# Three of the residual's four block loads issued ahead of v's turn through DRAM

**Profile.** The page is one execution under the profiler, slowest core; times in us unless marked ns, Lnnn a source line. Parts: engine busy times, 40 slices in busy tenths (PEclk is TensorE's granted clock), DMA queues, the critical chain, the costliest instruction groups (busy, mean ns, idle before and its releaser), DMA issues.

```text
span 1849.5 us, 25241 instructions; the slowest of 8 cores (1810.4 to 1849.5 us)
## 1 busy us (share of the span) xinstructions
PE 1547.6 (84%) x8674; PEld 752.9 (41%) x8832; DVE 774.8 (42%) x1283; ACT 579.2 (31%) x1107; POOL 215.8 (12%) x351
## 2 busy tenths in 40 slices
PE   0687777777767767629999999999999999999998
PEld 0243334333434333314444444444444444444443
DVE  4566566656665646431241332321422313223212
ACT  1465455455545544321111111211121212112110
POOL 1000303030303030330010000100100100001000
PEclk9898889888988879759999999999999999999999
DMA  9575667665756654963020120120110301201101
GB/s 201 99 126 60 172 101 186 89 171 96 176 93 161 75 151 91 312 245 119 13 91 34 35 102 1 58 80 1 69 69 23 113 1 47 91 1 57 57 1 57
DMA packets 114731, 172.26 MB, mean 93 GB/s; under 512 B 71056, under 2 KB 72208, under 8 KB 112912
## 3 DMA queue, kind: packets, MB, share of 16 engines
q1 hardware_dynamic: 105328, 129.21, 25.6%
q0 software_dynamic: 9280, 41.42, 11.7%
HBM read 144.93 MB, written 60.82 MB: 111 GB/s over the span
## 4 chain that ended last, share of the span: by engine, by line
PE 66%; SPq 9%; DVE 7%; DMA 6%; issue 5%; ACT 3%; POOL 2%; another core or an unknown queue 0%; DVEq 0%; ACTq 0%; POOLq 0%
PE ps L616 18%; PE ps L624 18%; PE ps L602 18%; SPq L222 7%; PE ps L435 4%; DMA arena<-x 4%; PE ps L414 2%; DMA v_d<-arena 2%; POOL arena L341 1%; DVE arena L830 1%; SPq L252 1%; ACT arena L679 1%; PE ps L476 1%; PE ps L426 1%; DVE stat L789 1%
## 5 line engine op out<-in xcount | busy, mean ns | idle before, releaser
L616 PE MATMUL ps<-arena 128*128 128x512 bf16 x1504 | 361.4, 380 | 2.9 <-DVE arena L948 1.1
L624 PE MATMUL ps<-arena 128*128 128x512 bf16 x1504 | 360.2, 379 | 1.7
L975 DVE SCALAR_TENSOR_TENSOR arena<-ps,arena 128x512 bf16<-128x512 f32 x192 | 132.6, 691 | 499.0 <-PE ps L624 499.0
L602 PE MATMUL ps<-arena 128*128 128x512 bf16 x1504 | 332.3, 379 | 1.7
L772 ACT ACTIVATE arena<-ps 128x512 bf16<-128x512 f32 x192 | 114.5, 596 | 506.9 <-PE ps L616 506.9
L321 POOL TENSOR_TENSOR stat<-stat,mhalf 128x1 f32<-128x1 f32 x128 | 70.9, 554 | 1407.2 <-DVE stat L795 1406.5
L616 PEld LDWEIGHTS ps<-arena 128*128 128x128 bf16 x1536 | 150.5, 98 | 183.3 <-issue 3.0
L624 PEld LDWEIGHTS ps<-arena 128*128 128x128 bf16 x1536 | 150.4, 98 | 181.8 <-issue 1.0
L602 PEld LDWEIGHTS ps<-arena 128*128 128x128 bf16 x1536 | 149.4, 98 | 176.3
L515 PE MATMUL ps<-arena 128*128 128x512 bf16 x496 | 144.4, 423 | 42.6 <-DVE arena L852 41.8
L679 ACT ACTIVATE arena<-ps,ngmax 128x128 bf16<-128x128 f32 x512 | 141.0, 394 | 60.9 <-DVE ngmax L835 60.6
(11 more groups left out here) (63 smaller groups left out, 1408.2 us busy)
## 6 DMA issues: line engine op xcount, KB each, us to landing
arena<-x SPq DMA_DIRECT2D x64, 512.0 KB, 6.8
arena<-x_d SPq DMA_DIRECT2D x64, 512.0 KB, 4.9
x_d<-arena POOLq DMA_DIRECT2D x32, 512.0 KB, 4.0
y<-arena SPq DMA_DIRECT2D x32, 512.0 KB, 2.6
arena<-arena SPq DMA_DIRECT2D x16, 512.0 KB, 20.0
v_d<-arena SPq DMA_DIRECT2D x8, 1024.0 KB, 4.4
arena<-v_d SPq DMA_DIRECT2D x128, 64.0 KB
arena<-wg_b SPq DMA_DIRECT2D x3, 2048.0 KB, 20.4
```

The source lines that it names most:

```text
L602: mm = e.matmul(ps[:, b, :], hb[:, k, s * 128:(s + 1) * 128], wd[:, k, half * 512:(half + 1) * 512], start=(k == 0), stop=(k == 23))
L616: mm = e.matmul(ps[:, m % 2, :], wg[:, k, m * 128:(m + 1) * 128], xT2[:, k, :], start=(k == 0), stop=(k == 7))
L624: mm = e.matmul(ps[:, 2 + m % 2, :], wu[:, k, m * 128:(m + 1) * 128], xT2[:, k, :], start=(k == 0), stop=(k == 7))
L975: e.scalar_tensor_tensor(hb[:, m, :], ps[:, 2 + m % 2, :], QSCALE, hb[:, m, :], ALU.mult, ALU.mult).then_inc(v_h, 1)
```

**Timings so far.**

- time, median of 3 runs (lowest, highest): 1857.5 us (1856.18, 1860.36)
- the profiled execution's own time: 1851.02 us
- span of the slowest core (core 2): 1849.5 us
- spans of the 8 cores: 1810.4 to 1849.5 us
- PE busy, share of the span: 1547.6 us, 84%
- DVE, ACT, POOL busy: 774.8, 579.2, 215.8 us
- from 900 us on: PE busy, granted clock: 935.88 of 949 us, 1.00
- five windows of 97 us in stage 1, 140 to 625 us: PE busy: 65.75 to 70.59 us each
- chain that ended last: PE, SP's issuing, DMA: 66%, 9%, 6%

**Task.**

```python
# attention, on layernorm(x)
q = (x @ Wq + bq).reshape(B, T, 16, 64)
k, v = split((x @ Wdown + bdown) @ Wup + bup)      # latent of 256, 16 heads of 64
att = softmax(einsum('bthd,btgd->bthg', q, k) / 8) # 16 x 16 for each token
out = einsum('bthg,btgd->bthd', att, v).reshape(B, T, 1024) @ Wout + bout
# the layer
x = x + layernorm(attention(layernorm(x)))
x = x + layernorm(ffn(layernorm(x)))   # silu(gate) * up, hidden 3072, int weights / 127
```

**Patch.** In each tile from the second on, SP issues the loads of blocks 0, 1 and 2 of the tile before into `xr` ahead of `turn_v(t)`, and that of block 3 behind it. Before, all four stood behind it. The loads of the last tile, the waits, the buffers and the other engines' programs are the same.

```diff
             for t in range(TILES):
+                if t > 0:
+                    for s in range(3):
+                        load_xr(t - 1, s)
                 turn_v(t)
                 if t > 0:
-                    for s in range(SUB):
-                        load_xr(t - 1, s)
+                    load_xr(t - 1, 3)
                 if t == TILES - 1:
```

**Effect.** The kernel now needs 2.9% less time.

| | before | after |
|---|---|---|
| time, median (lowest to highest), 4 runs each | 1858.29 us (1856.18 to 1860.36) | 1805.47 us (1803.24 to 1853.53) |
| ratio of the times | | 0.9712, 95% interval 0.9693 to 0.9731 |
| the profiled execution's own time | 1851.02 us | 1804.68 us |
| spans of the 8 cores | 1810.4 to 1849.5 us | 1797.5 to 1803.1 us |

What follows compares the result with a forecast made beforehand. In stage 1's score steps PE was held not by itself but by late x loads: some 71 us gained, perhaps 5 more, less 14, net about 62; 1857.5 - 62 gives 1795.5, predicted as 1796 us, range 1778 to 1822.

Steps and rivals of the forecast that it cites:

- That x's load is late because it stands behind the 16 issues: Stage 1, SP: v's store starts at 617.90 us, 16 loads follow, the first xr load comes only at 644.50, landing 8.19 later.
- That block 0's lateness stops TensorE through the root, the norm and the exponentials: Stage 1: POOL's late block 0 sum delays block 1's root, then ACT's norm before the exponentials; PE stands still 12.08 us.
- That SyncE finds no wait in front of the read-backs, and that block 3 has time: Slots of blocks 0 to 2 were stored long before, so SP should not wait before v's turn; block 3's sum is last.
- The way to slower, that x's loads hold up v: Three loads queue ahead of v's transfers, costing 3 us in each of seven tiles: 1878 us; slower by over 0.2%: 0.03.
- the main term: PE's idle time ahead of the score steps, 85.6 us in all, less small waits, leaves some 71 us to gain.
- small waits: PE's waits with other causes, expected to stay: 1.14 + 0.90 us in the tile shown, about 14 us in seven tiles.
- The second way to the same size, GpSimd's wait for x: POOL's wait for the loads, 86.1 us over eight tiles, seven of them touched, gives 75 us.
- The allowance for the next block's root behind the sum, 14 us: Block 1's root still stands behind block 0's sum, 2.35 us plus its store's issue; 2 us a tile left, 14 in all.
- That TensorE runs slowly behind each stall: PE resumes slowly after the stall, 0.58 against 0.38 us for the same matmul, perhaps 5 us more gain in all.

**Why the prediction was right, and which of its sizes were off.**

The main cause of the gain is that SyncE's issuing of v's 16 read-backs stood between v's store and the load of x that GpSimd needed first. In the tile with the longest stall that load went out 26.6 us behind v's store and landed 34.8 us behind it; in the changed kernel the sum that uses it starts 23.5 us behind the store. Until the load had landed GpSimd did not make the next block's root, ScalarE's norm with that root stood in front of the next exponentials, and TensorE stopped for 4.1 to 12.1 us in each of seven tiles. With the loads in front, GpSimd's wait for x on core 2 fell from 86.1 to 16.9 us and the kernel from 1858.29 to 1805.47 us.

- **That x's load is late because it stands behind the 16 issues: right, and shown.** With x's loads put at the start of the turn, behind v's store but ahead of the read-backs, the kernel took 1801.59 us. With x's loads left behind the turn and half of the read-backs left out, it took 1800.31 us; in the changed kernel the same omission left 1798.06 us. The cost needs both the order and the length of the turn. Whether an issue is long for its own sake or for the bytes behind it, no run tells.
- **That block 0's lateness stops TensorE through the root, the norm and the exponentials: right.** With block 0's load alone in front of the read-backs the kernel took 1814.26 us (one execution), and TensorE's wait ahead of the score steps was as small as with all three, 31.9 against 32.2 us, though block 1's sum waited 8.41 us for its x in one tile.
- **That SyncE finds no wait in front of the read-backs, and that block 3 has time: right.** The three loads went out in 1.59 us. Block 3's load, behind the read-backs, waits in SyncE for its slot's store, from 605.10 to 612.40 us in one tile, and no other engine waits for it. The Trainium skill says in "DMA: Bandwidth & Descriptors", section "Anatomy of one DMA — SWDGE (gpsimd) path", that a semaphore wait happens on the issuing sequencer before dispatch, not in the DMA engines; the trace agrees in that SyncE issues nothing in such a wait: in an earlier tile its read-backs ended at 171.47 us, block 3's load went out at 181.90 us, and the next four loads of its program at 182.36 us.
- **The way to slower, that x's loads hold up v: it did not come.** In the changed kernel the read-backs started 4.5 us behind v's store, and 4.9 us before. Where the three loads stood right behind v's store they started 7.2 us behind it, and the kernel still took 1801.59 us.
- **The size: 62 us were forecast and 52.8 came.** The step that failed is the main term: TensorE's idle time ahead of the score steps, 85.6 us in all, less 14 us of small waits was taken as some 71 us to be won. That idle time holds the first tile too, which has score steps but no residual: 13.4 us on core 2, and 13.7 us still after the change. By tile the stalls were 8.8, 4.1, 7.4, 6.2, 7.3, 12.1 and 10.8 us, 56.7 us in all; the prediction had looked at the tile with the longest. The second way to the same size, GpSimd's wait for x, priced at 75 us over seven tiles, did not catch it: the wait was 78.7 us there, but without it the sums still wait for ScalarE's norm, 22.0 us in the same seven tiles, which leaves 56.7 us.
- **The allowance for the next block's root behind the sum, 14 us, was about right in size.** The small waits ahead of the score steps grew by 3.0 us in the seven tiles (15.3 to 18.3), and the idle time ahead of the next tile's transposes by 7.2 us (54.6 to 61.8), 10.2 us together. That the root is what these wait for is not shown.
- **That TensorE runs slowly behind each stall: right, but worth more than the 5 us forecast.** Between the v stores of tiles 1 and 7 core 2 gained 46.7 us (556.6 to 509.9). The waits ahead of score steps gave 43.4 of it and those ahead of transposes took 7.6 back, which leaves some 11 us, an estimate by difference, for matmuls that ran faster. The granted clock of that stretch rose from 0.87 to 0.90 in the mean, and the matmuls of the projection took 423 ns in the mean before and 410 after.
- **The end of stage 1 was left out.** TensorE's idle time ahead of stage 2's transposes grew on core 2 from 34.4 to 44.0 us, 9.6 us given back. SyncE issues the last tile's x behind the loads of two weights of stage 2: GpSimd waited 7.4 us for it before and 16.9 us after. With the loads of its blocks 0 and 1 put ahead of the second weight GpSimd's wait went back to 7.2 us and TensorE's to 34.3 us. The kernel then took 1797.46 us on another chip, its ratio of 0.9688 not told apart from the 0.9712 of the change alone.

On core 2 the terms add up: 53.4 us less idle time ahead of the score steps and some 11 us from faster matmuls, less 7.2 and 9.6 us given back, make about 48 us, and its span fell by 47.8 us, from 1849.5 to 1801.7. The medians are 52.8 us apart.

The windows of core 2 in the kernel before show the slow work behind the longest stall: per window its length, then busy us of PE, PEld, DVE, ACT and POOL, then the granted clock, the DMA share and GB/s.

```profile
636.00:647.00 11.00, 8.47 (x58) 4.20 (x57) 8.04 (x14) 7.55 (x25) 0.82 (x2) 1.00 0.87 42
647.00:660.00 13.00, 0.92 (x5) 0.31 (x4) 3.51 (x6) 2.50 (x7) 4.87 (x5) 0.66 0.69 167
660.00:664.00 4.00, 3.48 (x17) 1.78 (x16) 1.89 (x2) 3.33 (x13) 2.77 (x4) 0.50 0.61 218
```

About the same stretch of the tile in the changed kernel:

```profile
600.00:612.00 12.00, 9.54 (x63) 4.57 (x61) 9.69 (x17) 9.35 (x30) 6.40 (x6) 1.00 0.81 76
612.00:616.00 4.00, 2.38 (x24) 2.11 (x24) 3.69 (x7) 3.17 (x9) 1.87 (x4) 0.71 0.75 233
```

The clock was at its upper level, 2.4 GHz (1.00), until the stall, fell in it, and the work behind it ran at the lower one, 1.2 GHz (0.50). Without the stall it holds to the end of the score steps and falls behind them, in the transposes. The Trainium skill says in "TensorE: Matmul & The Clock Gate", section "HAM oscillation — how this bites in real kernels", that idle gaps drop TensorE to its lower clock, so a wait costs more than its length; the trace agrees in that a matmul after the stall took 0.58 us against 0.38.

**What to carry to other kernels.**

A run of DMA issues on one engine takes that engine's time: 16 of them took 13 to 23 us here, and what stands behind them in the program starts that much later. So put a load that needs nothing in front of such a run, and read from its user's row by how much it must be early; here 32 us more brought nothing. Before pricing a stall by a whole group's idle time, split it by tile and leave out the tiles that the change doesn't touch, and follow the gain across the next stage boundary, where another queue of transfers may take it back.

**What the hardware showed that was not expected.**

The time to issue the same 16 read-backs of 64 KB each varied from 13.4 to 23.2 us between tiles of one core, after the change, and one issue took from 0.29 to 3.45 us. The runs do not show what sets it, nor whether the cost is one of each issue or of its bytes. Before the change the core whose read-backs took longest to issue, 137.6 us in seven tiles, ended 39.1 us behind the core where they took least, 114.1 us; after it the same sums ran from 111.3 to 138.9 us, and the spans lay within 5.6 us. A load of 512 KB of x took longer from issue to landing after the change, 11.0 against 6.8 us in the median of all 64 on core 2, and in the seven tiles that were changed GpSimd waited for none of them.
